# Attention row sums once per pair of steps: GpSimd adds two probability tiles, and the sums are folded to 128x16 by transfers before the reciprocal

## The chip, the cores and the metric

One core of one Trainium2 chip runs the whole program. Its engines are TensorE (PE, with its weight loads listed as PEld), VectorE (DVE), ScalarE (ACT), GpSimd (POOL) and SyncE (SP), which here only starts transfers. The metric is the device time of one execution in microseconds; the median of three runs is compared.

## The reference, cut to what matters

One transformer layer with adaptive layer norm on 2048 tokens of 512 channels: attention with 16 heads of 32 channels, then a gated feed-forward layer whose weights are packed 4-bit numbers.

```python
h = _layernorm(x, axis=-1) * (1 + ca) + sa
x = x + ga * _L0_attn_ref(h, w_qkv, b_qkv, w_out, b_out)
h = _layernorm(x, axis=-1) * (1 + cb) + sb
x = x + gb * _L0_ffn_ref(h, gate_up_packed, gate_up_scales, down_packed, down_scales)
# in _L0_attn_ref, q, k, v: [1, 16, 2048, 32]
attn = jnp.einsum('bhqd,bhkd->bhqk', q, k) * scale
attn = jnp.where(causal, attn, -jnp.inf)
attn = jax.nn.softmax(attn, axis=-1)
y = jnp.einsum('bhqk,bhkd->bhqd', attn, v)
```

## The kernel before

Phase A (layer norm, the projections to q, k, v) writes q, k and v to memory in HBM and ends some 200 us into the span. The attention follows, to about 767 us, and then the feed-forward layer in four chunks of 512 tokens. This case is about the attention.

The 16 heads are worked in NG = 4 groups of HG = 4 heads. In a group the queries come in NC = 4 chunks of C = 512, and for chunk c the keys come in 4(c+1) tiles of 128. One step is one (group g, chunk c, key tile k): 4 + 8 + 12 + 16 = 40 steps (NSTEP) in a group, 160 in all, listed in ROUND; START[g, c] is the step at which a chunk begins, so the chunks begin at steps 0, 4, 12, 24, then 40, 44, 52, 64, then 80, 84, 92, 104, then 120, 124, 132, 144. In the last four steps of a chunk the causal mask leaves 512, 384, 256 and 128 query columns (lo(c, k)).

In a step, PE makes the scores of four heads (sc_ps, three banks), ACT takes their exponentials into prob, and PE multiplies the probabilities of the step before with v (y_ps, values_product) and with a tile of ones (sum_ps, sums), which gives each query's sum of probabilities, the same 32 times over in the 32 partitions of a head. Softmax needs each query's maximum beforehand. So PE also makes "units" of scores with queries in the partitions (mx_ps, three banks), and DVE reduces each unit to its maximum. 640 units are spread by PLAN over the steps up to 142, four in a step (five or six in the first 21 steps). PE's order in a step is written out by hand: scores of two heads, a quarter of the units, the values product of the step before, a quarter, scores of two heads, a quarter, the sums of the step before, a quarter. DVE's order in a step is four parts, each with its quarter of the units first and then whatever else belongs there.

At the end of a chunk ACT copies y_ps and sum_ps to SBUF (copy_out). DVE takes the reciprocal of the 128x512 sums in four quarters and multiplies (normalize_heads, one step after the chunk's end). GpSimd sends the product to HBM (send). Beside that, DVE unpacks 24 pieces of 4-bit weights (decode, two instructions a piece) and GpSimd scales them: 16 pieces for the gate and up weights (unpack, one instruction), 8 for the down weights (unpack_down, three instructions and two transfers).

SP's queue holds everything that SyncE does, in order: in load(g) it waits for a step count and starts the seven loads of the next group's k, q and v, two steps apart, in steps 0 to 12, 40 to 52 and 80 to 92. A wait in this queue holds back all that stands behind it. The same holds for each engine's own queue.

## Time and profile before

| what | value |
|---|---|
| median of 3 runs | 1144.37 us (1143.95 to 1144.56) |
| the profiled execution, its own time | 1143.96 us |
| its span in the profile | 1142.2 us |
| busy over the span | PE 1026.6 us (90%), DVE 853.3 (75%), ACT 556.4 (49%), POOL 254.5 (22%) |

The span begins with the first instruction and ends with the last; the 1.8 us between it and the run's time lie outside. A busy share is a mean over stages with different limits, so the stages are looked at one by one below. PEclk is the clock that TensorE was granted, as a share of full speed: 1.00 is 2.4 GHz and 0.50 is 1.2 GHz.

### The profile page before, as it was taken

What the parts mean: (1) busy time and instruction counts of PE and PEld (TensorE: products, weight loads), DVE (VectorE), ACT (ScalarE), POOL (GpSimd) and SP (SyncE); (2) the same over time, 40 slices, a digit from 0 to 9 for tenths busy, and PEclk for the clock granted to TensorE, in tenths of its full rate; (3) what the DMA queues carried; (4) which work ended last, traced back from release to release, by engine and by line L of the source; (5) the groups of instructions that cost most, each with busy time, mean ns of one, the idle gap of its engine ahead of it and who ended that gap; (6) DMA issues with size and microseconds to landing.
All of it is one profiled execution on the core that took longest, in us unless ns stands there. A gap on an engine that the chain in (4) does not pass through costs nothing.

```text
span 1142.2 us, 28769 instructions
## 1 busy us (share of the span) xinstructions
PE 1026.6 (90%) x12112; PEld 562.7 (49%) x12112; DVE 853.3 (75%) x1463; ACT 556.4 (49%) x1052; POOL 254.5 (22%) x246
## 2 busy tenths in 40 slices
PE   3999976899997999999999999988998899899896
PEld 2888862443444444454344444443654555465354
DVE  6765666799779987799887986318778777877765
ACT  4221210655764667656576666664255234424533
POOL 0000000000232111125211140002433623543443
PEclk9999995899999999999999999999999999999998
DMA  9333259330123420146210210013001201200000
GB/s 316 124 122 129 83 166 191 76 91 24 44 66 79 111 73 24 29 101 176 62 38 27 86 57 3 10 43 133 4 7 37 74 1 37 73 0 0 16 23 37
DMA packets 46413, 79.81 MB, mean 70 GB/s; under 512 B 4562, under 2 KB 23506, under 8 KB 46162
## 3 DMA queue, kind: packets, MB, share of 16 engines
q1 hardware_dynamic: 37396, 51.19, 15.1%
q0 software_dynamic: 5296, 20.06, 5.7%
q10 hardware_dynamic: 3600, 6.82, 1.9%
q8 instruction: 92, 1.51, 0.6%
q14 instruction: 29, 0.24, 0.1%
HBM read 54.19 MB, written 23.86 MB: 68 GB/s over the span
## 4 chain that ended last, share of the span: by engine, by line
PE 53%; DVE 21%; ACT 5%; issue 4%; POOL 2%; DMA 1%; SPq 0%; DVEq 0%; ACTq 0%; POOLq 0%
DVE max_part L1134 8%; PE mx_ps L1350 8%; PE sc_ps L1402 8%; PE y_ps L1424 7%; PE sum_ps L1436 7%; DVE sums_sb L1153 4%; PE d_ps L1485 4%; PE d_ps L1486 3%; PE f_ps L1454 3%; PE acc_ps L1503 2%; PE acc_ps L1505 2%; PE acc_ps L1504 2%; DVE gu L1223 2%; ACT q_st L960 2%; PE a_ps L1485 1%
## 5 line engine op out<-in xcount | busy, mean ns | idle before, releaser
L1134 DVE TENSOR_REDUCE max_part<-mx_ps 128x1 f32<-128x512 f32 (+3 forms) x640 | 365.4, 604 | 89.1 <-PE mx_ps L1355 45.2
L971 ACT ACTIVATE prob<-sc_ps 128x512 f32<-128x512 f32 (+3 forms) x640 | 306.8, 533 | 202.0 <-PE sc_ps L1402 111.2
L1350 PE MATMUL mx_ps<-k_st,q_st 96*32 96x512 f16 (+3 forms) x2560 | 237.3, 363 | 39.3 <-DVE max_part L1134 22.7
L1223 DVE SCALAR_TENSOR_TENSOR gu<-d_ps,sc,gu 128x512 f32<-128x512 f32 x264 | 191.0, 747 | 66.7 <-PE d_ps L1486 63.3
L1402 PE MATMUL sc_ps<-q_st,k_st 97*32 97x512 f16 (+3 forms) x2560 | 187.9, 350 | 8.9 <-ACT q_st L960 8.0
L1350 PEld LDWEIGHTS mx_ps<-k_st,q_st 96*32 96x32 f16 x2560 | 73.9, 97 | 170.7 <-DVE max_part L1134 106.3
L1424 PE MATMUL y_ps<-prob,v_g 128*32 128x512 f32 (+3 forms) x1280 | 147.6, 532 | 2.3 <-ACT y L981 1.9
L1436 PE MATMUL sum_ps<-prob,ones 128*32 128x512 f32 (+3 forms) x1280 | 146.5, 528 | 0.0
L1000 ACT ACTIVATE gu<-a_ps,sc 128x512 f32<-128x512 f32 x88 | 60.5, 688 | 158.7 <-PE a_ps L1486 125.3
L1485 PE MATMUL d_ps<-h_hi_c,w_gu 128*128 128x512 f16 x264 | 103.0, 390 | 21.2 <-DVE gu L1223 20.4
L1402 PEld LDWEIGHTS sc_ps<-q_st,k_st 97*32 97x32 f16 x2560 | 68.5, 98 | 70.7 <-issue 22.8
L1486 PE MATMUL d_ps<-h_lo_c,w_gu 128*128 128x512 f16 x264 | 100.9, 382 | 0.0
L1503 PE MATMUL acc_ps<-w_dn,h_hi 128*128 128x512 f32 x176 | 96.4, 548 | 3.6 <-POOL h_lo L897 3.6
L891 POOL TENSOR_TENSOR h<-h,gu 128x512 f32<-128x512 f32 x43 | 55.6, 1294 | 116.7 <-DVE gu L1223 65.9
L897 POOL TENSOR_TENSOR h_lo<-h,h_hi 128x512 fp32r<-128x512 f32 x43 | 55.2, 1284 | 93.2 <-ACT h_hi L1015 93.2
L1485 PEld LDWEIGHTS d_ps<-h_hi_c,w_gu 128*128 128x128 f16 x264 | 25.5, 96 | 94.6 <-DVE gu L1223 54.7
L1505 PE MATMUL acc_ps<-w_dn,h_lo 128*128 128x512 f32 x176 | 69.5, 395 | 0.0
L1504 PE MATMUL acc_ps<-w_dn_lo_sb,h_hi 128*128 128x512 f32 x176 | 69.2, 393 | 0.0
L249 ACT ACTIVATE qf<-qk_ps,bias_qk 128x512 f32<-128x512 f32 x32 | 22.1, 690 | 88.6 <-PE qk_ps L429 88.0
L1355 PE MATMUL mx_ps<-mask_qk,identb 128*32 128x128 bf16 x1024 | 64.1, 231 | 0.0
L1153 DVE RECIPROCAL sums_sb<-sums_sb 128x128 f32<-128x128 f32 x64 | 59.8, 939 | 5.4 <-ACT sums_sb L984 5.4
L960 ACT CAST q_st<-sc_ps 1x512 f16<-1x512 f32 x64 | 36.9, 576 | 51.1 <-PE sc_ps L1385 49.4
(150 smaller groups left out, 1466.9 us busy)
## 6 DMA issues: line engine op xcount, KB each, us to landing
packed<-in_packed POOLq DMA_DIRECT2D x24, 352.0 KB, 3.5
qk_parts<-qs SPq DMA_DIRECT2D x32, 256.0 KB, 2.1
mod_w<-in_wmod ACTq DMA_DIRECT2D x6, 1024.0 KB, 7.1
k_st<-qk_parts SPq DMA_DIRECT2D x9, 512.0 KB, 5.0
q_st<-qk_parts SPq DMA_DIRECT2D x9, 512.0 KB, 4.9
v_rows<-vf SPq DMA_DIRECT2D x16, 256.0 KB, 2.0
v_g<-v_rows SPq DMA_DIRECT2D x4, 1024.0 KB, 6.8
y_cols<-y POOLq DMA_DIRECT2D x16, 256.0 KB, 2.7
```

Source lines behind the costliest of these rows:

```text
L971: nc.scalar.activation(prob[:, at % PR, j, lo(c, k):C], sc_ps[entry[0] % BR][:, lo(c, k):C], ACT.Exp).then_inc(prob_ready, 1)
L1134: nc.vector.reduce_max(max_part[:, t * HG + j, b:b + 1], mx_ps[n % XR][:, 0:bank_width(c, t, b)], X)\
L1153: nc.vector.reciprocal(sums_sb[:, cols], sums_sb[:, cols]).then_inc(recip_done, 1)
L1223: nc.vector.scalar_tensor_tensor(out=gu[:, o % 2, s, :], in0=d_ps[n % DB][:, :], scalar=sc_gu[:, s * IT + o, k:k + 1], in1=gu[:, o % 2, s, :],
L1350: last = nc.tensor.matmul(mx_ps[bank][strip, 0:w], q_st[s][0:ROWM, j, q0 + m * HD:q0 + (m + 1) * HD], k_st[s][0:ROWM, j, b * C:b * C + w], ...
L1402: last = nc.tensor.matmul(bank[strip, a:C], k_st[s][0:ROWM + 1, j, k * P + m * HD:k * P + (m + 1) * HD], q_st[s][0:ROWM + 1, j, c * C + a: ...
L1424: nc.tensor.matmul(y_ps[j * HD:(j + 1) * HD, a:C], v_g[g % 2][:, k, j * HD:(j + 1) * HD], prob[:, at % PR, j, a:C], start=(k == 0), stop=( ...
L1436: last = nc.tensor.matmul(sum_ps[j * HD:(j + 1) * HD, a:C], ones[:, :], prob[:, at % PR, j, a:C], start=(k == 0), stop=(k == STEPS[c] - 1) ...
L1485: nc.tensor.matmul(out[:, :], w_gu[:, k, cols], h_hi[:, k, :], start=True, stop=False)
L1486: nc.tensor.matmul(out[:, :], w_gu[:, k, cols], h_lo[:, k, :], start=False, stop=True)\
L1503: nc.tensor.matmul(acc_ps[r][:, :], h1_hi[:, t % HB, toks], w_dn[:, t, :], start=(t == 0), stop=False)
L1505: last = nc.tensor.matmul(acc_ps[r][:, :], h1_lo[:, t % HB, toks], w_dn[:, t, :], start=False, stop=(t == IT - 1))
```

## The change

- PE no longer sums each step. GpSimd adds the probabilities of two successive steps, head by head, in place (add_pair: four additions of up to 128x512 for each of 80 pairs), and PE sums the pair once, in the even step that begins four steps after the pair's first (LATE = 4). prob grows from 3 to 6 tiles. The semaphore step_done is replaced by values_done, pair_added and pair_done, and the waits of SP's loads are put on pair_done.
- ACT copies y at the chunk's end as before and the sums three steps into the next chunk. SP then writes the 128x512 sums to HBM and reads one row of each head back as 32x16, so that the 4 x 512 different sums fill a 128x16 tile (fold: one write, a wait, four reads). DVE inverts 128x16 instead of 128x512 (invert_sums). SP writes the result to HBM and reads it back spread over 32 partitions a head (spread: one write, a wait, four reads), and DVE multiplies (scale_heads). Counted from the step e at which the chunk has ended, these stand at e+3 (copy), e+4 (fold), e+7 (invert), e+6 (spread, on SP, which waits for the reciprocal), e+9 (scale) and e+10 (send).
- SP's program is written out step by step: in an iteration the load, if one is due, stands ahead of fold and spread.
- GpSimd gives the 16 scalings of gate and up weights and the 8 copies of the down weights' high parts to ACT (unpack, high_down), and keeps the rest (scale_down, low_down).
- y has a semaphore for each of its two buffers; bits is gone and the decode works in place.

```diff
-    BR, XR, PR = 3, 3, 3
+    BR, XR, PR = 3, 3, 6
+    LATE = 4
+    COPIED = 3
+    FOLD, TURN, SPREAD, SCALE, SEND = (COPIED + n for n in (1, 4, 3, 6, 7))
...
+            def load(g, n):
+                s = g % 2
+                if g > 1 or n:
+                    sp.wait_ge(pair_done, (max(0, g - 1) * NSTEP + PACE * n) // 2)
...
+            def fold(n):
+                sp.wait_ge(sums_copied, n + 2)
+                sp.dma_start(io["sums_row"][:, :], sums_sb[:, :]).then_inc(sums_out, 16)
+                sp.wait_ge(sums_out, 16 * n + 16)
+                for j in range(HG):
+                    sp.dma_start(folded[j * HD:(j + 1) * HD, :],
+                                 io["sums_row"][j * HD, :].rearrange("(i e) -> i e", i=HD)).then_inc(folded_loaded, 16)
+            def spread(n):
+                sp.wait_ge(recip_done, n + 1)
+                sp.dma_start(io["recip_row"].rearrange("j (i e) -> (j i) e", i=HD), folded[:, :]).then_inc(recip_out, 16)
+                sp.wait_ge(recip_out, 16 * n + 16)
+                sp.wait_ge(y_done, n + 1)
+                for j in range(HG):
+                    sp.dma_start(recip[j * HD:(j + 1) * HD, :], io["recip_row"][j, :].partition_broadcast(HD))\
+                      .then_inc(recip_loaded, 16)
...
+            for at in range(len(ROUND) + SPREAD + 1):
+                for g in range(1, NG):
+                    if (at - max(0, g - 1) * NSTEP) in range(0, 7 * PACE, PACE):
+                        load(g, (at - max(0, g - 1) * NSTEP) // PACE)
...
+                for (g, c), start in START.items():
+                    if at == start + STEPS[c] + FOLD:
+                        fold(g * NC + c)
+                    if at == start + STEPS[c] + SPREAD:
+                        spread(g * NC + c)
...
+            def add_pair(m):
+                g, c, k = ROUND[2 * m + 1]
+                a = lo(c, k)
+                pool.wait_ge(values_done, 2 * m + 1)
+                for j in range(HG):
+                    pool.wait_ge(prob_ready, HG * (2 * m + 1) + j + 2)
+                    nc.gpsimd.tensor_tensor(prob[:, 2 * m % PR, j, a:C], prob[:, 2 * m % PR, j, a:C],
+                                            prob[:, (2 * m + 1) % PR, j, a:C], ALU.add).then_inc(pair_added, 1)
+            def scale_down(n):
...
+                nc.gpsimd.tensor_tensor(down_val[:, :], values(n), down_scale[:, :], ALU.mult).then_inc(down_decoded, 1)
+            def low_down(n):
...
+                if is_down(n):
+                    scale_down(n)
+                for n in PIECES_AT[at - 1] if at else []:
+                    if is_down(n):
+                        low_down(n)
+                if at % 2:
+                    add_pair(at // 2)
...
+            def unpack(n):
+                act.wait_ge(masked, n + 1)
+                nc.scalar.activation(w_gu_all[:, g * GU + p * PW:g * GU + (p + 1) * PW], values(n), ACT.Copy,
+                                     scale=2.0 ** 14).then_inc(gu_decoded, 1)
+            def high_down(n):
+                act.wait_ge(down_decoded, d + 1)
+                nc.scalar.copy(w_dn_all[:, at:at + PW], down_val[:, :]).then_inc(down_hi_done, 1)
...
+            def invert_sums(n):
+                dve.wait_ge(folded_loaded, 16 * HG * (n + 1))
+                nc.vector.reciprocal(folded[:, :], folded[:, :]).then_inc(recip_done, 1)
+            def scale_heads(n):
+                dve.wait_ge(recip_loaded, 16 * HG * (n + 1))
+                dve.wait_ge(y_copied, n + 2)
+                nc.vector.tensor_tensor(y[:, n % NC % 2, :], y[:, n % NC % 2, :], recip[:, :], ALU.mult).then_inc(y_done, 1)
...
-                if at:
-                    sums(at - 1)
+                if at % 2 == 0 and at >= LATE:
+                    sums((at - LATE) // 2)
```

## Rows read from the trace of the kernel before

**Rows 1.** The page: busy time of each engine, share of the span.
```profile
PE 1026.6 (90%) x12112; PEld 562.7 (49%) x12112; DVE 853.3 (75%) x1463; ACT 556.4 (49%) x1052; POOL 254.5 (22%) x246
```

**Rows 2.** Busy time by chunk of the attention; columns as in the first line.
```profile
core 0: us, PE busy (x) PEld busy (x) DVE busy (x) ACT busy (x) POOL busy (x), PEclk, DMA share, GB/s
222.84:253.78 30.94, 28.99 (x576) 13.00 (x569) 29.15 (x52) 17.93 (x39) 0.55 (x1) 1.00 0.31 79
...
441.28:496.60 55.32, 53.58 (x1008) 24.59 (x1004) 44.15 (x81) 37.56 (x76) 7.99 (x9) 1.00 0.11 33
496.60:510.22 13.62, 11.79 (x268) 6.15 (x260) 13.59 (x24) 7.00 (x20) 4.81 (x6) 1.00 0.53 133
...
715.22:766.62 51.40, 49.92 (x604) 22.89 (x600) 12.40 (x21) 32.52 (x66) 1.05 (x2) 1.00 0.02 6
sum 556.62, PE 524.65 PEld 249.59 DVE 438.95 ACT 353.16 POOL 101.66; mean PE 32.79 PEld 15.60 DVE 27.43 ACT 22.07 POOL 6.35
```

**Rows 3.** PE in order of time in a full step: start, length, line, tile, count.
```profile
561.97 0.61 PE L1402 MATMUL sc_ps<-q_st,k_st 97*32 97x512 f16 x8
562.40 0.39 PE L1350 MATMUL mx_ps<-k_st,q_st 96*32 96x512 f16 x4
562.62 1.03 PE L1436 MATMUL sum_ps<-prob,ones 128*32 128x512 f32 x8
563.48 0.39 PE L1350 MATMUL mx_ps<-k_st,q_st 96*32 96x512 f16 x4
```

**Rows 4.** DVE, then ACT, in the same step, in order of time.
```profile
561.72 0.58 DVE L1119 TENSOR_SCALAR bits<-packed,shift 128x704 int32<-128x704 int32 x1
562.22 1.32 DVE L1134 TENSOR_REDUCE max_part<-mx_ps 128x1 f32<-128x512 f32 x2
563.45 0.52 DVE L1124 TENSOR_SCALAR code<-bits 128x704 int32<-128x704 int32 x1
```
```profile
562.41 1.09 ACT L971 ACTIVATE prob<-sc_ps 128x512 f32<-128x512 f32 x2 [0.65 <-PE sc_ps L1402]
```

**Rows 5.** The page's costliest groups: the reciprocal's line (busy us, mean ns).
```profile
L1153 DVE RECIPROCAL sums_sb<-sums_sb 128x128 f32<-128x128 f32 x64 | 59.8, 939 | 5.4 <-ACT sums_sb L984 5.4
```

**Rows 6.** Transfers by line: queue, count, KB each, median us from issue to landing.
```profile
k_st<-qk_parts SPq DMA_DIRECT2D x9, 512.0 KB, 5.0
q_st<-qk_parts SPq DMA_DIRECT2D x9, 512.0 KB, 4.9
v_rows<-vf SPq DMA_DIRECT2D x16, 256.0 KB, 2.0
...
shift<-in_shifts SPq DMA_DIRECT2D x1, 0.5 KB, 2.3
```

**Rows 7.** Two transfers in flight together: issue on SP's and POOL's queues, then landing.
```profile
380.88 0.30 SPq L740 DMA_DIRECT2D q_st<-qk_parts  x1
```
```profile
381.38 0.58 POOL L864 DMA_DIRECT2D y_cols<-y  x1 [6.28 <-DVE y L1157]
```
```profile
q_st<-qk_parts SPq DMA_DIRECT2D x1, 512.0 KB, 5.0
```
```profile
y_cols<-y POOLq DMA_DIRECT2D x1, 256.0 KB, 5.0
```

**Rows 8.** DVE in order of time at the gates of step 40.
```profile
351.98 1.97 DVE L1165 TENSOR_TENSOR gab<-gab,gate_rows 128x512 f32<-128x512 f32 x1
353.88 1.48 DVE L1166 TENSOR_SCALAR gate_rows<-gate_rows 128x512 f32<-128x512 f32 x1
355.28 1.66 DVE L1168 CAST sc<-sc 128x88 f32<-128x88 f16 x1
```

**Rows 9.** PE behind these: idle time in brackets; then its granted clock.
```profile
357.60 0.44 PE L1350 MATMUL mx_ps<-k_st,q_st 96*32 96x512 f16 x4 [4.72 <-DVE max_part L1134]
```
```profile
357.90:361.20 3.30, 3.30 (x40) 1.28 (x36) 2.86 (x5) 0.92 (x2) 0.00 (x0) 0.50 0.32 109
```

**Rows 10.** POOL and DVE side by side, in order of time.
```profile
317.08 1.53 POOL L832 TENSOR_TENSOR down_val<-code,down_scale 128x704 f32<-128x704 f16 x1 [0.94 <-DVE code L1124]
```
```profile
317.48 0.69 DVE L1134 TENSOR_REDUCE max_part<-mx_ps 128x1 f32<-128x512 f32 x1 [0.22 <-PE mx_ps L1350]
```

**Rows 11.** POOL's groups by shape: busy us, mean ns.
```profile
L891 POOL TENSOR_TENSOR h<-h,gu 128x512 f32<-128x512 f32 x43 | 55.6, 1294 | 116.7 <-DVE gu L1223 65.9 <-ACT h L1007 50.8
...
L904 POOL TENSOR_TENSOR ht_c<-ht_c,x 128x512 f32<-128x512 f32 x15 | 20.8, 1420 | 7.6 <-DVE ht_c L1260 7.6
L842 POOL TENSOR_TENSOR down_lo<-down_val,w_dn 128x704 fp32r<-128x704 f32 x8 | 13.6, 1697 | 1.0 <-DMA w_dn_lo<-down_lo 0.4
...
L832 POOL TENSOR_TENSOR down_val<-code,down_scale 128x704 f32<-128x704 f16 x8 | 12.2, 1530 | 5.9 <-DVE code L1124 5.9
```

More of the change, by code:

```diff
@@ L747, in _ @@
-            for g in range(1, NG):
-                load(g)
+                if g > 1 or n:
+                    sp.wait_ge(pair_done, (max(0, g - 1) * NSTEP + PACE * n) // 2)
+                if n == 6:
+                    sp.dma_start(v_g[s][:, :, :], io["v_rows"][:, g * P:(g + 1) * P].rearrange("(t p) d -> p t d", p=P))\
+                      .then_inc(v_loaded[s], 16)
+                else:
+                    stack, tile, parts, loaded = ((k_st, g + KT, (0, 1, 0), k_loaded),
+                                                  (q_st, g, (0, 0, 1), q_loaded))[n % 2]
+                    sp.dma_start(stack[s][n // 2 * HD:(n // 2 + 1) * HD, :, :],
+                                 io["qk_parts"][tile, parts[n // 2]].rearrange("(j d) s -> d j s", j=HG))\
+                      .then_inc(loaded[s], 16)
@@ L1076, in _ @@
                 if k == 0 and at:
-                    copy_out(*ROUND[at - 1][:2])
+                    copy_values(g * NC + c - 1)
+                if k == COPIED and at > COPIED:
+                    copy_sums(g * NC + c - 1)
+                for n in PIECES_AT[at]:
+                    if is_down(n):
+                        high_down(n)
+                    else:
+                        unpack(n)
                 for row in ROWS_AT[at]:
@@ L1291, in chunk @@
                         tail_norm(i - 1, (0, 1))
[L1292 to L1293 removed]
+                    if first and o == 2:
+                        invert_sums(NG * NC - 1)
+                    if first and o == 4:
+                        scale_heads(NG * NC - 1)
                     if not last and o == NORM_AT:
@@ L1311, in _ @@
                     for (g, c), start in START.items():
-                        if at == start + STEPS[c] + DELAY - 1:
-                            normalize_heads(g, c, part)
+                        if at == start + STEPS[c] + TURN and part == 0:
+                            invert_sums(g * NC + c)
+                        if at == start + STEPS[c] + SCALE and part == 0:
+                            scale_heads(g * NC + c)
                     for n in PIECES_AT[at] if part % 2 == 0 else []:
@@ L1423, in values_product, with sums @@
                 for j in range(HG):
-                    nc.tensor.matmul(y_ps[j * HD:(j + 1) * HD, a:C], v_g[g % 2][:, k, j * HD:(j + 1) * HD],
-                                     prob[:, at % PR, j, a:C], start=(k == 0), stop=(k == STEPS[c] - 1),
-                                     tile_position=(0, j * HD))
-            def sums(at):
-                g, c, k = ROUND[at]
+                    last = nc.tensor.matmul(y_ps[j * HD:(j + 1) * HD, a:C], v_g[g % 2][:, k, j * HD:(j + 1) * HD],
+                                            prob[:, at % PR, j, a:C], start=(k == 0), stop=(k == STEPS[c] - 1),
+                                            tile_position=(0, j * HD))
+                last.then_inc(values_done, 1)
+            def sums(m):
+                g, c, k = ROUND[2 * m]
                 a = lo(c, k)
+                pe.wait_ge(pair_added, HG * (m + 1))
                 if k == 0:
@@ L1436, in sums @@
                     last = nc.tensor.matmul(sum_ps[j * HD:(j + 1) * HD, a:C], ones[:, :],
-                                            prob[:, at % PR, j, a:C], start=(k == 0), stop=(k == STEPS[c] - 1),
+                                            prob[:, 2 * m % PR, j, a:C], start=(k == 0), stop=(k == STEPS[c] - 2),
                                             tile_position=(0, j * HD))
-                last.then_inc(step_done, 1)
+                last.then_inc(pair_done, 1)
             def out_product(i, t):
@@ L1554, in _ @@
             values_product(len(ROUND) - 1)
-            sums(len(ROUND) - 1)
+            for m in range((len(ROUND) - LATE) // 2, len(ROUND) // 2):
+                sums(m)
             for f in range(KT):
                 transposes(0, f)
-            pe.wait_ge(decoded, NPIECE + 2)
+            pe.wait_ge(gu_decoded, NPIECE - NG * DOWN_PIECES)
             pe.wait_ge(down_hi_done, NG * DOWN_PIECES)
```

179 lines of the change are left out of this document (79 added, 100 removed).

## The prediction

> **What bounds the kernel now.** I read the page first: PE is busy 90% of the span, DVE 75% [rows 1]. A mean over three stages says little about a change in one, so next came the busy times by chunk, cut at ACT's copies of y [rows 2]. The attention takes 556.6 us of the span, with PE busy 524.7 and DVE 439.0. In the long chunks PE sets the pace: steps 65 to 80 take 55.3 us with PE busy 53.6, DVE 44.2, ACT 37.6. In the four-step chunks DVE does: 13.59 of 13.62 us. So two engines bound the attention in turn, with little between them.
>
> The order in time inside a full step shows what a piece is worth, by the distance from start to start, since the lengths of PE's rows overlap [rows 3]: two heads' scores 0.43, a unit 0.22, the four sums 0.86 us. DVE takes 0.66 for a unit, 2.6 to 2.7 a step; ACT takes 0.55 for an exponential, 2.2 a step [rows 4]. A full step of 2 x 0.44 + 4 x 0.22 + 2 x 0.86 = 3.5 us is PE's.
>
> Then I looked for what happens when DVE is held up, since the change puts two new waits for transfers into DVE's queue. The trace has one such case: at step 40 three instructions keep DVE from its units for 4.9 us (351.98 to 356.87) [rows 8]. PE, with three banks for units, runs dry and stands idle 4.72 us, and after it resumes its granted clock is 0.50, 1.2 GHz, for 3.3 us (357.9 to 361.2) [rows 9]. So a hold on DVE is paid almost in full by PE, and about 3.3 / 2 = 1.65 us more for the clock.
>
> **The change, part by part.** *Sums once per pair.* By columns, the masked steps of a chunk cost 0.86 + 0.65 + 0.43 + 0.22 = 2.16 us. Before: 96 full steps x 0.86 + 16 x 2.16 = 117.1 us [rows 3]. After: 48 x 0.86 + 16 x (0.86 + 0.43) = 61.9. PE is relieved of 55.2 us.
>
> *Reciprocals.* 64 x 0.94 = 60 us leave DVE [rows 5], and 16 of 128x16 come (an estimate by columns from the same row plus a start: about 0.25 each). Where PE sets the pace that is hidden. In the three four-step chunks that DVE binds, the chunk falls to PE's 11.8 - 0.9 + 0.3 = 11.2 instead of 12.7 [rows 2]: 3 x 1.5 = 4.5 us more. Steps 5 to 12 (DVE 29.15 of 30.94) give 0.8 more. In the last chunk, without units, PE's step would fall to 2.17 us and ACT's 2.18 takes over: 0.5 us back. **Gain: 55.2 + 4.5 + 0.8 - 0.5 = 60 us.**
>
> *SP's queue.* This is the part I think decides. load(g, n) of iteration b + 2n (b = 0, 40, 80) waits for pair_done of b/2 + n, which includes pair b/2 + n - 1. Its sums are made by PE in step b + 2n + 2. So SP, in these iterations, stands two to three steps behind its own numbering. Behind the wait stand fold and spread. The chunk that ends at e = 4: fold in iteration 8 waits for step 10's sums, DVE wants the folded sums in step 11; spread in iteration 10 waits for step 12's, DVE wants the result in step 13. The same holds for e = 40 (fold after step 46, wanted in 47; spread after 48, wanted in 49), e = 44 (50/51, 52/53), e = 80 and e = 84: ten places, five folds and five spreads, each issued just before it is needed.
>
> What one costs, with T the end of those sums on PE. Fold: wake 0.1, the 512 KB load first, landing 5.1 after its issue [rows 6], the sums' write 0.5 behind it (y_cols, issued 0.5 us after a load, landed 5.0 later, 0.5 after the load, where a transfer of its size takes 2.0 alone [rows 6, 7]), wake 0.1, four issues at 0.3, the last of which starts 0.9 later [rows 7], landing 2.3 (the smallest transfer, rows 6): T + 9.0; inverted at T + 9.25. DVE reads a unit (0.66, 0.1 for the signal) and PE may go on. PE alone would have got to the unit that needs this bank at T + 4 x 0.43 + 0.86 + 4 x 0.22 less rounding, some 3.3 us; this step has no sums. It waits 9.25 + 0.77 - 3.3 = 6.7 us. Spread: 0.1 + 4.9 + 0.5 + 0.1 + 0.9 + 2.0, and 0.7 for the product (a 128x512 pass over SBUF as the reduction in rows 10): 9.2 + 0.77 - 3.3 = 6.6. Ten: 5 x 13.3 = 66 us, and 10 x 1.65 = 16 for the clock [rows 9]. **Cost 82 us.** Ends: if the loads ahead delay nothing, fold is 0.1 + 0.3 + 2.0 + 0.1 + 0.9 + 2.0 = 5.4 and the wait 3.1, the spread's 3.6, in all 34 with no drop of the clock; if the transfers go strictly one behind the other (5.1 + 2.0, and twice the time at the lower clock), 85 + 33 = 118. I take the middle because rows 7 show such a transfer finishing with the load, not before it.
>
> For the other ten chunks in the loop SP is on time: the sums are copied at about e + 4.1, the fold takes 5.4 us or 1.8 steps, wanted at e + 7.3. The spread has two steps, 6.1 us, against 5.4. Nothing, with a sliver to spare.
>
> *DVE's waits for GpSimd.* The rows of step 40 show this too: each of the three instructions overlapped GpSimd's scaling of a piece, and the 128x512 product took 1.97, where a reduction of that size beside the same GpSimd instruction took its usual 0.69 [rows 8, 10]. So units are safe, and the 48 decode instructions (0.58 and 0.52 [rows 4]) are not: GpSimd will be adding 5.2 of each 6.1 us (4 x 1.294 [rows 11]), and the mean rest of an addition is 0.65, so 48 x 0.85 x 0.65 = 26 us on DVE. In the long chunks DVE has that room (44.2 - 3.8 + 4 x 1.1 = 44.8 of 49.3). I take 6 us for bunching; ends 0 and 26. The Trainium skill says the same of these instructions (SBUF — State Buffer, Who interferes with whom: a VectorE instruction with two SBUF inputs or in a two-port mode and a GpSimd instruction shut each other out for the whole instruction, tensor_reduce never). By that rule alone, with the waits on the path throughout, the sum would be 20 us higher; the trace agrees with the rule on both halves, but not that all of it is on the path.
>
> *GpSimd's load.* A pair of full steps has 2 x 3.46 - 0.86 = 6.1 us, the additions take 5.2. A down piece still costs GpSimd 1.53 + 1.70, two issues of 0.58 and some 0.6 of waits, 5.0 us [rows 7, 11]. In steps 24 to 35 that is 31 + 15 = 46 us of work in 36.6: up to 10 late, of which 1.5 steps, 4.6 us, are covered by LATE. And ACT's copy of the high part waits for scale_down behind those additions, with the next exponentials queued behind it. I take 8 us for the eight pieces; ends 2 and 25 (half of them fall among SP's stops, where GpSimd catches up). The gating of the output weights and the bias (16 instructions of at most 1.3 us in steps 124 to 134, between pairs) make it late again: 2 us, ends 0 and 8. The 16 scalings moved to ACT, some 0.75 each by columns, are hidden in the long chunks (ACT 37.6 of 55.3 us). The feed-forward layer does not change but for four reciprocals less in its first chunk, counted at nothing.
>
> **Sum.** -60 + 82 + 6 + 8 + 2 = +38. The profiled execution took 1143.96 us, its span 1142.2, and it lies 0.4 under the median of 1144.37: 1144.4 + 38, rounded up, **1183 us**. All low ends: -60 + 34 + 0 + 2 + 0 = -24; all high ends: -55 + 118 + 26 + 25 + 8 = +122.
>
> **The rivals.** (1) *The transfers are quick and the change wins.* If a write behind a load starts at once, each of the ten stops costs PE 3.1 to 3.6 us and, idle for less than in rows 9, it may keep its clock. Then -24 to about -5: 1120 to 1140 us. For it: y_cols in rows 7 is one case and on another queue. Against it: even alone each chain needs two dependent transfers after T, and DVE has about 2 us. The point that decides is 44 us for the ten, 4.4 a stop: below it the kernel is faster. (2) *GpSimd sets the pace.* If an addition takes 1.42 (as one group in rows 11) or more, a pair takes 5.7 of 6.1 us and every down piece and gated tile comes through to PE: some 20 us on top, 1203. (3) *DVE's waits for GpSimd lie on the path*, 26 instead of 6: 1203 too. (4) *PE's gain isn't one*, because DVE's 2.7 a step plus decoding follows close behind PE's 3.05: losing a third of it makes 1203. For (2) to (4): the margins are under 1 us a pair. Against: rows 2 leave each of them room over a whole chunk.
>
> **How the numbers follow.** Forecast, slower by SP's stops with small change around: 0.68. Rival 1: 0.17, of which 0.03 so near to 44 us that nothing is seen. Rivals 2, 3 and 4: 0.05 each, all slower. So faster by over 0.2% 0.14, within 0.2% (about what a measurement of this kernel can tell) 0.03, slower 0.83. The forecast's own range is 1150 to 1222; to leave out no more than 2 in 10 the range takes in the upper part of rival 1: 1136 to 1222.
>
> **What would show it.** Right: in the changed profile DVE idles for 5 us or more before the 128x16 reciprocal and before the product, waiting for folded and recip, five times each near steps 11, 13, 47 to 53 and 87 to 93, PE idles behind it waiting for a unit's bank, and its clock is 0.50 after it; SP's writes of sums start right after a load. The sums' busy time halves; long chunks away from the stops (steps 65 to 80) take about 49 us instead of 55. Wrong: these idle times are under 3 us; or PE's longest waits are for pair_added (GpSimd's additions), or ACT's for scale_down; or the long chunks don't get shorter.

## The result, and the profile after

The changed kernel takes 1258.48 us (median of four, 1257.62 to 1260.08), beside 1144.16 us before on the same chip: a ratio of 1.1, 95% interval 1.0987 to 1.1013. The forecast was 1183 with 1222 as its upper end. So the direction was right and the size was not: +114 us where +38 was predicted. The profiled execution's span is 1256.8 us, against 1142.2.

The page of the changed kernel, busy time by engine, answers to [rows 1]:

```profile
PE 1026.7 (82%) x11472; PEld 552.6 (44%) x11472; DVE 845.7 (67%) x1415; ACT 567.7 (45%) x1076; POOL 556.9 (44%) x541
```

PE is busy just as long as before, though it makes half the sums (of 1280 such matmuls, 640 are left). Their line before, and then after:

```profile
L1436 PE MATMUL sum_ps<-prob,ones 128*32 128x512 f32 (+3 forms) x1280 | 146.5, 528 | 0.0
```
```profile
L1509 PE MATMUL sum_ps<-prob,ones 128*32 128x512 f32 (+1 forms) x640 | 84.6, 604 | 2.8 <-POOL prob L857 2.8
```

Busy time does not tell work from clock. The chunks of the attention after the change, cut as in [rows 2] and with the same columns (the granted clock is the third figure from the end):

```profile
222.99:259.85 36.86, 27.94 (x536) 13.03 (x532) 26.59 (x48) 18.11 (x40) 15.53 (x16) 0.91 0.26 66
...
395.65:445.05 49.40, 29.04 (x464) 12.46 (x460) 21.75 (x42) 19.23 (x42) 17.11 (x19) 0.77 0.36 80
...
496.98:547.82 50.84, 48.31 (x940) 22.84 (x936) 42.45 (x78) 39.32 (x79) 39.52 (x37) 1.00 0.16 47
547.82:562.77 14.95, 11.62 (x244) 7.05 (x240) 10.68 (x19) 7.71 (x21) 10.20 (x12) 0.89 0.35 88
562.77:625.45 62.68, 33.53 (x468) 13.75 (x464) 30.61 (x43) 19.40 (x42) 26.14 (x29) 0.69 0.34 83
...
824.79:873.76 48.97, 46.57 (x551) 20.95 (x544) 10.35 (x18) 31.78 (x65) 36.29 (x33) 1.00 0.05 18
sum 650.77, PE 509.97 PEld 230.21 DVE 423.73 ACT 356.25 POOL 397.91; mean PE 34.00 PEld 15.35 DVE 28.25 ACT 23.75 POOL 26.53
```

Where nothing stands in the way, the change does what it was costed for: the long chunk at 496.98 takes 50.8 us, at full clock, where it took 55.3 [rows 2]. The chunks that follow a group's end are the ruin, the second of them most: 62.7 us with PE busy for 33.5 of them at a granted clock of 0.69. Summed over windows of 1 us from ACT's first copy of y to its last, PE's time in the attention splits into work (busy time times granted clock), idle time and clock (busy time times what the clock lacks). Before: 510.3 + 31.7 + 1.7 = 543.8 us. After: 461.2 + 140.8 + 48.8 = 650.8. So the change took 49.1 us of work from PE and gave it 109.1 us of idle time and 47.1 us of slow clock. The feed-forward layer and the rest take the other 7.6.

Three kinds of wait make up most of the idle time. The first is SP's queue. SP's issues around one such place in the changed kernel, in order of time:

```profile
416.94 0.32 SPq L761 DMA_DIRECT2D q_st<-qk_parts  x1
417.30 0.43 SPq L777 DMA_DIRECT2D recip_row<-folded  x1
422.12 1.69 SPq L781 DMA_DIRECT2D recip<-recip_row  x4
```

DVE there and one place before, in order of time (idle time and what ended it in brackets):

```profile
410.93 0.25 DVE L1220 RECIPROCAL folded<-folded 128x16 f32<-128x16 f32 x1 [6.82 <-DMA folded<-sums_row]
...
425.38 0.69 DVE L1226 TENSOR_TENSOR y<-y,recip 128x512 f32<-128x512 f32 x1 [6.99 <-DMA recip<-recip_row]
```

PE behind these two, and its granted clock in the stretch after the second (columns as in the chunks above):

```profile
411.78 0.62 PE L1421 MATMUL mx_ps<-k_st,q_st 96*32 96x512 f16 x4 [4.63 <-DVE max_part L1204]
...
427.23 0.62 PE L1421 MATMUL mx_ps<-k_st,q_st 96*32 96x512 f16 x4 [7.33 <-DVE max_part L1204]
```
```profile
427.23:430.50 3.27, 3.27 (x40) 1.47 (x44) 2.46 (x5) 1.91 (x5) 1.97 (x3) 0.50 0.22 41
```

The write of the reciprocals is issued 0.36 us behind a 512 KB load, and the reads that wait for it start 4.82 us later, so the write lands about when such a load does [rows 6, 7]. DVE stands for 7 us, PE runs out of banks for units, and it comes back at 1.2 GHz (0.50) for over 3 us. There are ten such stops, between 4.22 and 7.72 us, 65.9 us together: five before folded sums, 6.1 us in the mean, and five before spread reciprocals, 7.1.

Two things stand ahead of the write in SP's queue, the load's wait and the load itself. In the kernel with the loads later (below), where neither does, the write of the reciprocals lands 1.4 us after its issue (median). By that, as an estimate, some 3.4 of the 7 us are the load's and the rest is SP standing at the load's wait. No run parts the two.

The second kind is not a wait for a semaphore. It lies inside DVE's instructions. DVE in order of time at two places:

```profile
344.33 5.45 DVE L1226 TENSOR_TENSOR y<-y,recip 128x512 f32<-128x512 f32 x1 [0.62 <-DMA recip<-recip_row]
...
568.24 8.69 DVE L1214 TENSOR_SCALAR max<-row_max 128x16 f16<-128x16 f32 x1
```

GpSimd at the same two places:

```profile
339.34 9.89 POOL L857 TENSOR_TENSOR prob<-prob 128x512 f32<-128x512 f32 x8
...
568.26 1.53 POOL L867 TENSOR_TENSOR down_val<-code,down_scale 128x704 f32<-128x704 f16 x1
569.74 4.92 POOL L857 TENSOR_TENSOR prob<-prob 128x512 f32<-128x512 f32 x4
574.61 0.58 POOL L886 DMA_DIRECT2D down_scale<-in_down_scales  x1
575.21 1.68 POOL L880 TENSOR_TENSOR down_lo<-down_val,w_dn 128x704 fp32r<-128x704 f32 x1
```

PE behind them:

```profile
350.44 0.62 PE L1421 MATMUL mx_ps<-k_st,q_st 96*32 96x512 f16 x4 [4.97 <-DVE max_part L1204]
...
576.99 0.63 PE L1456 MATMUL sc_ps<-ident,max 128*1 128x128 f16 x16 [5.22 <-DVE max L1214]
```

A scaling of y that takes 0.69 us elsewhere takes 5.45, and ends when a run of eight additions on GpSimd does (349.23, then 349.78). A conversion of 16 numbers a partition, 0.17 us elsewhere, takes 8.69: through scale_down, four additions, the issue of a transfer and low_down, to 576.93 where low_down ends at 576.89. No row of GpSimd in there shows idle time in brackets; each addition does have a wait for its probabilities before it, but these were ready.

Not every such instruction waits so long. DVE's scalings, conversions, decodings and gate instructions in the attention took over 0.1 us more than their usual time in the kernel without additions in 25 cases; in seven of these they were held over four to six GpSimd instructions, in the others over one or two. Some of the short ones lie inside a run. One conversion, and GpSimd beside it:

```profile
686.68 1.32 DVE L1214 TENSOR_SCALAR max<-row_max 128x16 f16<-128x16 f32 x1
```
```profile
684.22 4.98 POOL L857 TENSOR_TENSOR prob<-prob 128x512 f32<-128x512 f32 x4 [2.21 <-PE y_ps L1495]
```

The third addition ends at 687.97, the conversion at 688.00, and the fourth addition follows at 687.92 without idle time in brackets. What lets DVE in here and not at 569.74 is not shown.

The third kind is ACT behind GpSimd. The waits of the changed kernel, engine by engine (us in total, times, longest us):

```profile
DVE folded L1220 <- DMA folded<-sums_row: 37.0, 6, 8.0
DVE y L1226 <- DMA recip<-recip_row: 36.2, 7, 7.4
ACT w_dn L1046 <- POOL down_val L867: 33.3, 8, 11.2
PE sc_ps L1473 <- ACT prob L1013: 25.2, 29, 3.5
```

ACT's copy of the high part of a w_down piece (L1046) waits for scale_down, which stands behind the additions in GpSimd's queue, and the next exponentials wait in ACT's queue behind it.

Last, one stop in the feed-forward layer, on SP, DVE and PE in order of time:

```profile
900.12 1.70 SPq L781 DMA_DIRECT2D recip<-recip_row  x4
902.02 0.40 SPq L785 DMA_DIRECT2D xy<-y_cols  x1
```
```profile
907.25 0.43 DVE L1244 CAST y_hi<-xy 128x512 fp32r<-128x512 f32 x1 [6.47 <-DMA xy<-y_cols]
```
```profile
909.13 0.61 PE L1558 MATMUL d_ps<-h_hi_c,w_gu 128*128 128x512 f16 x1 [7.13 <-DVE gu L1291]
```

The load of y for the second chunk of 512 tokens stands in SP's queue behind the folding of the attention's last chunk.

### The profile page after: what moved, and what is told of

It reads as the page before. It is cut to its first block, busy times and chain, and to the rows that moved or that the text cites. A ratio compares the mean times of both kernels' runs of the same rounds, so it can differ in the third digit from the quotient of the medians.

```text
span 1256.8 us, 28011 instructions
## 1 busy us (share of the span) xinstructions
PE 1026.7 (82%) x11472; PEld 552.6 (44%) x11472; DVE 845.7 (67%) x1415; ACT 567.7 (45%) x1076; POOL 556.9 (44%) x541
## 3 DMA queue, kind: packets, MB, share of 16 engines
q1 hardware_dynamic: 48148, 59.85, 16.1%
## 4 chain that ended last, share of the span: by engine, by line
PE 44%; DVE 14%; POOL 7%; issue 7%; DMA 7%; ACT 5%; SPq 1%; DVEq 0%; ACTq 0%; POOLq 0%
PE mx_ps L1421 7%; PE y_ps L1495 6%; PE sc_ps L1473 6%; DVE max_part L1204 4%; PE sum_ps L1509 4%; PE d_ps L1558 4%; POOL prob L857 4%; PE d_ps L1559 3%; PE f_ps L1527 3%; PE acc_ps L1576 2%; DMA recip_row<-folded 2%; PE acc_ps L1578 2%; PE acc_ps L1577 2%; DVE y L1226 2%; DMA sums_row<-sums_sb 2%
## 5 line engine op out<-in xcount | busy, mean ns | idle before, releaser
L1204 DVE TENSOR_REDUCE max_part<-mx_ps 128x1 f32<-128x512 f32 (+3 forms) x640 | 361.7, 604 | 128.5 <-PE mx_ps L1421 65.3
L857 POOL TENSOR_TENSOR prob<-prob 128x512 f32<-128x512 f32 (+2 forms) x320 | 331.2, 1065 | 178.9 <-PE y_ps L1495 138.5
L1013 ACT ACTIVATE prob<-sc_ps 128x512 f32<-128x512 f32 (+3 forms) x640 | 301.0, 534 | 221.8 <-PE sc_ps L1473 132.3
L1473 PE MATMUL sc_ps<-q_st,k_st 97*32 97x512 f16 (+3 forms) x2560 | 204.2, 371 | 40.2 <-ACT prob L1013 25.2
L1495 PE MATMUL y_ps<-prob,v_g 128*32 128x512 f32 (+3 forms) x1280 | 161.2, 579 | 2.7 <-ACT y L1023 1.8
L1473 PEld LDWEIGHTS sc_ps<-q_st,k_st 97*32 97x32 f16 x2560 | 71.4, 102 | 125.4 <-ACT prob L1013 57.9
L1558 PE MATMUL d_ps<-h_hi_c,w_gu 128*128 128x512 f16 x264 | 103.1, 391 | 26.1 <-DVE gu L1291 25.3
L927 POOL TENSOR_TENSOR h<-h,gu 128x512 f32<-128x512 f32 x43 | 55.6, 1292 | 123.8 <-DVE gu L1291 63.4
L933 POOL TENSOR_TENSOR h_lo<-h,h_hi 128x512 fp32r<-128x512 f32 x43 | 55.2, 1284 | 93.2 <-ACT h_hi L1077 93.2
L1509 PE MATMUL sum_ps<-prob,ones 128*32 128x512 f32 (+1 forms) x640 | 84.6, 604 | 2.8 <-POOL prob L857 2.8
L1002 ACT CAST q_st<-sc_ps 1x512 f16<-1x512 f32 x64 | 36.8, 575 | 64.1 <-PE sc_ps L1456 62.7
## 6 DMA issues: line engine op xcount, KB each, us to landing
k_st<-qk_parts SPq DMA_DIRECT2D x9, 512.0 KB, 5.5
q_st<-qk_parts SPq DMA_DIRECT2D x9, 512.0 KB, 4.9
```

Of the source, the lines that this page charges most:

```text
L857: nc.gpsimd.tensor_tensor(prob[:, 2 * m % PR, j, a:C], prob[:, 2 * m % PR, j, a:C], prob[:, (2 * m + 1) % PR, j, a:C], ALU.add).then_inc(p ...
L1013: nc.scalar.activation(prob[:, at % PR, j, lo(c, k):C], sc_ps[entry[0] % BR][:, lo(c, k):C], ACT.Exp).then_inc(prob_ready, 1)
L1204: nc.vector.reduce_max(max_part[:, t * HG + j, b:b + 1], mx_ps[n % XR][:, 0:bank_width(c, t, b)], X)\
L1473: last = nc.tensor.matmul(bank[strip, a:C], k_st[s][0:ROWM + 1, j, k * P + m * HD:k * P + (m + 1) * HD], q_st[s][0:ROWM + 1, j, c * C + a: ...
L1495: last = nc.tensor.matmul(y_ps[j * HD:(j + 1) * HD, a:C], v_g[g % 2][:, k, j * HD:(j + 1) * HD], prob[:, at % PR, j, a:C], start=(k == 0), ...
L1509: last = nc.tensor.matmul(sum_ps[j * HD:(j + 1) * HD, a:C], ones[:, :], prob[:, 2 * m % PR, j, a:C], start=(k == 0), stop=(k == STEPS[c] - 2),
```

## The experiments

The theory after the result: three separate causes, each with a price of its own. SP's stops; DVE held through whole runs of additions; ACT behind scale_down. The rival: the waits cover one another, so that removing one only lengthens the next. All times are medians; the kernel before had 1143.8 to 1144.4 us beside them, and ratios are to it.

### The loads later in SP's queue

```diff
-                    if (at - max(0, g - 1) * NSTEP) in range(0, 7 * PACE, PACE):
-                        load(g, (at - max(0, g - 1) * NSTEP) // PACE)
+                    if (at - LATER - max(0, g - 1) * NSTEP) in range(0, 7 * PACE, PACE):   # LATER = 3
+                        load(g, (at - LATER - max(0, g - 1) * NSTEP) // PACE)
```

> The k, q and v loads stand three turns later in SP's queue, behind the folded reads of the chunk that ended and not ahead of them; all else is as in the changed kernel. Theory (three separate causes of the lost time): the ten stops at the first chunks of a pair of heads, 65.9 us of TensorE idle in the changed kernel's trace, go, and with them the some 25 us that its clock lost in the stretches around them: about 1168 us, 1160 to 1185, with the 5 us waits of L1226 and the waits of ACT's L1046 still there. Rival (the waits hide one another: what DVE does not wait for on SP it waits for on GpSimd, whose run of additions is then in full course): 1230 us or more.

1179.69 us (ratio 1.0314, 1.0285 to 1.0344): 78.8 us less than the changed kernel. The ten stops are gone. The waits of this kernel's DVE, and the line of the scaling of y (shortest, median and longest in ns, first and last start):

```profile
DVE y L1227 <- DMA recip<-recip_row: 3.4, 4, 2.3
```
```profile
L1227 DVE TENSOR_TENSOR y<-y,recip x16: 676/701/5706, 253.3 to 841.5; 128x512 f32<-128x512 f32 x16
```

PE's idle time in the attention falls from 140.8 to 83.2 us and its clock loss from 48.8 to 26.8. The longest scaling still takes 5.7 us. So SP's stops are one cause. Of their 65.9 us, 57.6 are gone from the idle time; the other waits grew into 8 us of their place.

### The additions in turn

```diff
                 pool.wait_ge(values_done, 2 * m + 1)
+                if scaled_down[0]:
+                    pool.wait_ge(down_decoded, scaled_down[0])
                 for j in range(HG):
                     pool.wait_ge(prob_ready, HG * (2 * m + 1) + j + 2)
+                    if m or j:
+                        pool.wait_ge(pair_added, HG * m + j)
...
             def scale_down(n):
+                pool.wait_ge(pair_added, HG * pairs[0])
```

Here `pairs[0]` is the number of pairs queued so far, and `scaled_down[0]` that of scaled pieces.

> Each addition on GpSimd waits for the semaphore of the one before it, so that no two stand back to back in its pipe; the same holds between scale_down and the additions. Theory (a DVE instruction with two inputs waits as long as GpSimd's additions follow each other without a gap, through four to eight of them): the 5 us waits of L1226 and of the 128x16 form of L1214 fall to at most one addition, 1.3 us; some 28 us of TensorE idle and some 8 us of clock go, about 1223 us, 1210 to 1235. Rival (the waits have another cause, such as the order of the queues or the port itself however the additions are spaced): L1226 keeps its mean of about 2.0 us and the time stays at 1258 or rises by 320 gaps of some 0.1 us on GpSimd.

1232.23 us (1.0744, 1.0705 to 1.0784): 26.3 us less than the changed kernel, though GpSimd only waits more. The scaling's line in this kernel:

```profile
L1236 DVE TENSOR_TENSOR y<-y,recip x16: 680/692/1724, 270.9 to 894.9; 128x512 f32<-128x512 f32 x16
```

The longest falls from 5.70 us to 1.72, its own 0.69 and not quite one addition. That is the theory's number, and it is not a matter of the queues' order, which is as it was.

### The high part later in ACT's queue

```diff
                 for n in PIECES_AT[at]:
-                    if is_down(n):
-                        high_down(n)
-                    else:
+                    if not is_down(n):
                         unpack(n)
+                for n in PIECES_AT[at - 1] if at else []:
+                    if is_down(n):
+                        high_down(n)
...
-                for n in PIECES_AT[at - 1] if at else []:
+                for n in PIECES_AT[at - 2] if at >= 2 else []:
                     if is_down(n):
                         low_down(n)
```

> ACT's high_down of a w_down piece stands one step later in ACT's queue, and GpSimd's low_down one step later too, so that scale_down has a step more before ACT waits for it. Theory (ACT stands behind a late scale_down and TensorE behind ACT's exponentials): ACT's eight waits at L1046, 33.3 us, go, and of TensorE's idle some 20 us with 8 to 10 us of clock: about 1230 us, 1220 to 1240. Rival (the waits of DVE and SP set these steps anyway): 1258 us, within 5 us.

1250.63 us (1.0927, 1.0905 to 1.0949). The theory's range was missed; the 7.8 us gained are nearer to the rival. ACT's wait went, from 33.3 to 2.4 us, but DVE's grew. The waits of this kernel, and its scaling of y and conversion of maxima by shape (busy us, mean ns):

```profile
ACT w_dn L1046 <- POOL down_val L867: 2.4, 4, 1.3
```
```profile
L1227 DVE TENSOR_TENSOR y<-y,recip 128x512 f32<-128x512 f32 x16 | 36.0, 2250 | 35.6 <-DMA recip<-recip_row 35.5
L1215 DVE TENSOR_SCALAR max<-row_max 128x16 f16<-128x16 f32 x16 | 24.9, 1558 | 0.6
```

In the changed kernel their means were 2032 and 1206 ns. Here the rival was right in part: what PE no longer waited for on ACT it waited for on DVE, which was held by GpSimd. PE's waits for the exponentials in the attention fell from 25.2 to 8.5 us, those for DVE's units and maxima rose from 98.3 to 118.0. If so, the same edit must be worth more where the additions stand in turn:

> The changed kernel with additions in turn and with high_down and low_down a step later, SP's loads where they were. Theory (a later high_down gave only 8 us by itself because DVE's waits for runs of additions grew to 2.25 us a scaling; without runs it gives the 19 that it gave where the loads stand later): 1232 less 19, about 1213 us, 1205 to 1220. Rival (it gives 8 us wherever SP's stops remain, since these steps are late anyway): 1224 us, or more.

1209.14 us (1.0557, 1.0539 to 1.0575): 23.1 us less than with the turns alone.

### No additions

```diff
-                    nc.gpsimd.tensor_tensor(prob[:, 2 * m % PR, j, a:C], prob[:, 2 * m % PR, j, a:C],
-                                            prob[:, (2 * m + 1) % PR, j, a:C], ALU.add).then_inc(pair_added, 1)
...
+                for e in range(2):
+                    b = lo(c, k + e)
...
+                        last = nc.tensor.matmul(sum_ps[j * HD:(j + 1) * HD, b:C], ones[:, :],
+                                                prob[:, (2 * m + e) % PR, j, b:C], start=(k + e == 0),
+                                                stop=(k + e == STEPS[c] - 1), tile_position=(0, j * HD))
```

> GpSimd adds nothing; TensorE sums both steps of a pair in the pair's last step, over ones, as before the change. The output is the reference's. All else, the folding by transfers too, is as in the changed kernel. Theory (three causes): TensorE's work rises by the 49 us at full clock that the pairs saved, and the waits for GpSimd go, 28 us of DVE's and 20 of ACT's as TensorE idle with some 18 us of clock: about 1240 us, 1225 to 1255. Rival (only SP's stops matter, and the waits for GpSimd cover one another): 1258 + 49, about 1300 us.

1251.71 us (1.094, 1.0922 to 1.0959), in the theory's range. PE's work is back at 511.6 us, and yet the kernel is 7 us faster than with the additions: among SP's stops they cost more than they save. The longest scaling of y here takes 0.69 us.

### The edits together, and one left out at a time

In the next kernels SP also spreads the last chunk's reciprocals behind the loads for the feed-forward layer, and the 7.13 us stop there is gone. All edits together:

> The changed kernel with all of it together: loads three turns later, additions in turn, high_down and low_down a step later, and SP's folding of the last chunk's sums behind the loads that the feed-forward layer needs. Theory (three separate causes, and the saving of the pair sums is real): from the 1179.7 us with the later loads go some 7 us for the last chunk's folding, some 26 for the turns (the changed kernel gained 26 from them alone) and up to 20 for ACT's waits: 1115 to 1140 us, below the 1143.8 us of the kernel before. Rival (one wait takes the other's place, as the run with high_down alone later suggests): not under 1144 us.

1126.32 us (0.9861, 0.9835 to 0.9888): 1.4% faster than the kernel before, the fastest kernel here. Without the turns:

> Loads three turns later, high_down and low_down a step later, the last chunk's folding behind the feed-forward loads; the additions follow each other as they come. Theory (DVE's waits for runs of additions stay and are worth some 26 us): 1155 to 1170 us, some 25 us above the run that has the turns too. Rival (with SP and ACT out of the way GpSimd is no longer late, its additions no longer stand in runs, and turns have nothing to give): within 5 us of the run that has the turns too.

1170.95 us (1.0232, 1.0215 to 1.0249), a little over the theory's range. The turns are worth 44.6 us here, against 26.3 in the changed kernel; that SP's stops gave GpSimd time to catch up there would explain it, but no run shows it alone. DVE, GpSimd and PE of this kernel at its worst place, in order of time:

```profile
326.22 10.70 DVE L1229 TENSOR_TENSOR y<-y,recip 128x512 f32<-128x512 f32 x1
```
```profile
326.57 9.80 POOL L859 TENSOR_TENSOR prob<-prob 128x512 f32<-128x512 f32 x8
```
```profile
337.57 0.62 PE L1424 MATMUL mx_ps<-k_st,q_st 96*32 96x512 f16 x4 [9.51 <-DVE max_part L1207]
```

Without the later high part:

> Loads three turns later, additions in turn, the last chunk's folding behind the feed-forward loads; high_down stays in its step. Theory (the turns are worth here what they were worth in the changed kernel): 1179.7 less 7 less 26, about 1147 us, 1138 to 1155. Rival (the gaps between the additions make GpSimd late for ACT and TensorE, which e2 did not show while SP's stops gave it time): 1165 us or more.

1145.38 us (1.0017, 1.0004 to 1.003), as the theory gave it; the later high part is worth 19.1 us.

### How long a run holds DVE

Only every second, or every fourth, addition waits for the one before it; all else as with the edits together.

```diff
-                    if m or j:
+                    if j % 2 == 0 and (m or j):     # and j % 4 == 0
                         pool.wait_ge(pair_added, HG * m + j)
```

With runs of two:

> As the run with all of it together, but only every second addition waits for the one before it, so runs of two stand back to back. Theory (a DVE instruction waits to the end of a run of additions): the longest L1227-form scaling of y takes at most 0.68 us of its own and two additions of 1.26, 3.2 us, against 1.9 with turns for each and 10.7 with none; time 1126 to 1140 us. Rival (any turn at all lets DVE in at the next addition, or the runs' length does not matter): longest wait as with turns for each, 1.9 us, and 1126 us.

With runs of four:

> As the run with all of it together, but only the first addition of a pair of steps waits for the last of the pair before, so runs of four stand back to back. Theory: the longest scaling of y takes 0.68 and four additions of 1.26, 5.7 us; time 1140 to 1160 us, between 1126 with turns for each and 1171 with none. Rival: longest 1.9 us and 1126 us.

1129.37 us (0.987, 0.9852 to 0.9887) with runs of two and 1134.69 us (0.9927, 0.9909 to 0.9944) with runs of four. The second came out 5 us below the theory's range: one wait in four additions, with those at scale_down, gives back 36.3 of the 44.6 us. The waits follow the runs' length, and one place shows it side by side. DVE with a turn for each addition, in the kernel with all edits, where the four additions start at 601.01 and take 5.54 us:

```profile
600.99 1.34 DVE L1227 TENSOR_SCALAR max<-row_max 128x16 f16<-128x16 f32 x1
```

DVE and GpSimd with runs of two:

```profile
605.12 2.56 DVE L1227 TENSOR_SCALAR max<-row_max 128x16 f16<-128x16 f32 x1
```
```profile
605.14 5.14 POOL L867 TENSOR_TENSOR prob<-prob 128x512 f32<-128x512 f32 x4
```

and with runs of four:

```profile
604.98 4.98 DVE L1227 TENSOR_SCALAR max<-row_max 128x16 f16<-128x16 f32 x1
```
```profile
605.00 4.92 POOL L867 TENSOR_TENSOR prob<-prob 128x512 f32<-128x512 f32 x4
```

The same conversion meets the same four additions: with a turn for each, they hold it for one of them, 1.34 us; cut in two by a wait, for two, 2.56 us; uncut, to the end of all four. Over all its 16 executions the longest is 1.58 us with turns for each, 2.56 with twos, 4.98 with fours and 8.67 with none. The 1.58 is a conversion behind scale_down, which takes 1.53; the kernel of the next section that adds nothing has one of 1.58 too. The longest scaling of y, for which both theories gave a number, came out shorter. With twos it is 1.53 us, where 3.2 were expected and turns for each have 1.89: none of the 16 was held for two whole additions. With fours it is 4.05, where 5.7 were expected: it began in the second of the four.

### What the folding costs by itself, and what the additions are worth

> The folding by transfers without the additions: GpSimd adds nothing, TensorE sums both steps of a pair as before the change; loads three turns later, and the last chunk's folding behind the feed-forward loads. The output is the reference's. Theory (the folding costs only what it delays in SP's queue; the run without additions had 99.8 us of TensorE idle in attention, of which SP's ten stops were 66, and the rest is what the kernel before had too): 1140 to 1155 us. Rival (the waits behind GpSimd's scale_down belong to the folding's DVE order, or the gains do not add up): about 1251.7 less 79 less 7, 1166 us, or more.

1164.21 us (1.0188, 1.0169 to 1.0207): the theory's range was missed, and something in the folding's version costs 20 us although SP is clear and GpSimd adds nothing. PE's waits named ACT, so the high part was put a step later here too:

> The folding by transfers without the additions (TensorE sums both steps of a pair; the output is the reference's), loads three turns later, the last chunk's folding behind the feed-forward loads, and now high_down and low_down a step later. Theory (what the folding alone cost, 1164 against 1144 us, is ACT behind GpSimd's scale_down at the pieces of w_down, since the trace there has 26 us of such waits and TensorE 24 us of idle behind ACT's exponentials): 1142 to 1150 us; and the additions with turns are then worth some 20 us net, not the 49 of TensorE's work that they save. Rival (the folding itself, by DVE's order or its transfers): 1160 us or more.

1141.77 us (0.9977, 0.9967 to 0.9988), just under the theory's range. PE's wait for ACT's exponentials without that edit, and with it:

```profile
PE sc_ps L1473 <- ACT prob L1013: 23.8, 24, 3.5
```
```profile
PE sc_ps L1474 <- ACT prob L1013: 5.9, 17, 0.9
```

So ACT stood behind scale_down even where GpSimd adds nothing. The folding without the additions, with the scalings that the change moved to ACT, gains 2.4 us once SP and ACT are in order (1.4 to 3.8 by the interval). The additions, in turn, gain another 15.4, where the theory had some 20. PE's busy line in the kernel with all edits, and two of its waits in the attention:

```profile
PE 987.1 (88%) x11472; PEld 539.6 (48%) x11472; DVE 818.8 (73%) x1415; ACT 567.5 (50%) x1076; POOL 571.5 (51%) x541
```
```profile
PE mx_ps L1434 <- DVE max_part L1217: 13.4, 18, 3.4
PE sum_ps L1522 <- POOL prob L867: 10.7, 8, 2.8
```

PE's time in the attention, from windows of 1 us as above:

| kernel | us | PE work at full clock | idle | clock |
|---|---|---|---|---|
| before | 543.8 | 510.3 | 31.7 | 1.7 |
| changed | 650.8 | 461.2 | 140.8 | 48.8 |
| loads later | 571.5 | 461.5 | 83.2 | 26.8 |
| additions in turn | 624.0 | 461.7 | 123.8 | 38.5 |
| high part later | 642.2 | 458.8 | 139.2 | 44.2 |
| in turn, high part later | 604.8 | 461.3 | 109.8 | 33.7 |
| no additions | 642.6 | 511.6 | 99.8 | 31.2 |
| all edits, no turns | 569.2 | 461.2 | 84.7 | 23.3 |
| all edits, fours | 533.7 | 463.0 | 56.4 | 14.3 |
| all edits | 525.4 | 463.6 | 52.1 | 9.7 |
| all edits, no additions | 542.6 | 512.0 | 23.9 | 6.7 |

## Why the prediction was right in direction and wrong in size

One way through the runs splits the +114.3 us: the later loads 78.8; from there to the kernel with turns and the last chunk's folding put off 34.3, about 7 of it the feed-forward stop and 27 the turns; the high part 19.1; and what is left then lies 17.8 below the kernel before. 78.8 + 34.3 + 19.1 - 17.8 is the 114.3, but for rounding. Another order would give other shares (the turns 26 to 45, the high part 8 to 23), since the waits hide each other in part.

Set against the terms of the sum, the 76 us between +38 and +114 are 42 from the gain (60 in the sum, 17.8 left once the three causes are gone), 21 from DVE's waits for GpSimd (27 for 6), 9 from GpSimd's load (19 for 8 and 2) and 7 from the feed-forward layer, less 3 from SP's queue (79 for 82). So two steps failed. The larger is the gain: PE's relief was counted as time, and what the additions themselves cost PE was put at nothing. The other is the size of DVE's waits for GpSimd.

- *Sums once per pair* was sound as far as PE's work goes: 49.1 us at full clock, where 55.2 were worked out from distances of starts.
- *Reciprocals* was high: of the 5.3 us from chunks that DVE sets, less 0.5, the folding by itself showed 2.4 in all.
- *SP's queue* held: ten places, 65.9 us of idle time for 66 (folds 6.1 for 6.7, spreads 7.1 for 6.6). That the later loads then gave back 78.8 us for 82 is in part luck: the idle time fell by 57.6 only, and the clock's share by 22.0, where 16 were costed. The term's high end of 85 comes to some 82 by its own numbers, 1.5 us more for each stop; nothing hangs on it. Rival 1 falls with that: the ten had a mean of 6.6 us of idle time alone, where it needed less than 4.4 with the clock.
- *DVE's waits for GpSimd* is the second step that failed: "the mean rest of an addition is 0.65, so 48 x 0.85 x 0.65 = 26 us on DVE [...] I take 6 us for bunching; ends 0 and 26". Three things were off. A wait can last through a run of additions, not only one addition's rest. The instructions concerned are not only the 48 decodings: the scaling of y and the conversion of the maxima wait too, and PE waits behind those directly. Beside the kernel without additions the changed kernel's 48 decodings took 6.4 us longer in all (32.5 against 26.1), where 26 were worked out; its 16 scalings took 21.5 longer (32.5 against 11.0) and its 16 conversions 14.6 (19.3 against 4.7). That the decodings' 6.4 is near the 6 in the sum is luck. And it lies on the path: the turns alone are worth 26 to 45 us. Its half on the units held, DVE's reductions kept their mean of 604 ns.
- What the additions cost even in turn was in no term; this is the first step that failed. With all edits, from the kernel without additions to that with them, PE loses 48.4 us of work and gets back 28.2 of idle time and 3.0 of clock. By the two traces PE's waits in these stretches grow by 9.3 us for the additions themselves (the rest of the 10.7 above comes after the last copy of y), by 13.1 for ACT (24.8 against 11.7) and by 5.0 for DVE (16.1 against 11.1). Part of ACT's share is its copy of y: it waits 9.8 us in three places until an earlier chunk's y, which GpSimd sends, is out, and 0.7 without the additions. No run takes these shares apart by cause.
- *GpSimd's load* was named rightly and sized low: 8 us in the sum, 19 to 23 where DVE's waits did not cover it. Of what was to show the forecast wrong, ACT's waits for scale_down were there (33.3 us), and PE's for pair_added were not (2.8).
- The *feed-forward layer* "counted at nothing" cost 7 us. The reciprocals in its first chunk were considered, but not the queue behind them: load_y comes after the spreading on SP.
- *The clock*: 16 us for the ten stops, 47 in all. In the table it rises with the idle time, though not strictly (1.7 with 31.7, 6.7 with 23.9), so it was low for every idle time that was not in the sum.
- The rivals 2 and 3 were put as alternatives to the forecast, each 20 us on top. Rival 3 happened with it, and at more than its price. Of rival 2 the condition did not hold, since a 128x512 addition took 1.29 us in the mean where it needed 1.42, but its consequence did: down pieces came through to PE. The sum of all high ends, +122, would have held the result; the range stopped at 1222, +78, for which no sum is given, and the chances took the rivals one at a time.

## What to carry to other kernels

Give a helper engine's instructions a gap. Where VectorE has short instructions on the path that can be shut out by GpSimd, GpSimd work that falls behind can turn into an unbroken run, and here a wait on its own last instruction between two of them gave back 26 to 45 us for a few lines. Before queueing a small dependent transfer, read the same queue for a wait or a large transfer just ahead: moving the loads, with their waits, three turns later was worth 79 us. Work taken off the busiest engine is not yet time: of 48 us of PE's work that the additions saved, 15 were left even at their best. And when several costs are each "small with a bound", count them as coming together: the one cause (GpSimd late) moved three of the terms at once.

## What the runs showed of the hardware

A conversion of 16 numbers a partition on DVE, 0.17 us alone, takes 1.34, 2.56 and 4.98 us as the GpSimd additions that it meets stand alone, in twos and in fours, and up to 8.69 in a longer run. In these places GpSimd does not give way between two instructions that follow without idle time; a wait for its own last instruction lets DVE in, and one such wait makes four additions 5.14 us instead of 4.92. The issue of a transfer between two instructions did not (574.61 above). It is not without exception: the conversion at 686.68 got in after one addition. The Trainium skill (SBUF — State Buffer, Who interferes with whom) says that of the two the one that issues second blocks until the first has finished; with turns the traces agree, 1.34 us beside an addition and 1.58 beside a scale_down of 1.53, and the longer runs go beyond it, since DVE waits for instructions that GpSimd starts after it began to wait. Being first did not always help: the scaling of y listed at 326.22 starts 0.35 us before GpSimd's run at 326.57 and still ends after it, at 336.92. With runs of four, one that starts at 319.55, before additions that start at 319.98, takes its own 0.68 us. What parts the two is not shown.

PE's granted clock after three of its stops in the changed kernel, of 1.99, 2.69 and 4.97 us (columns as in the chunks):

```profile
314.00:317.00 3.00, 3.00 (x60) 1.28 (x61) 2.27 (x6) 2.48 (x6) 2.66 (x4) 1.00 0.26 66
332.70:335.70 3.00, 3.00 (x36) 1.21 (x40) 1.25 (x2) 1.95 (x5) 3.00 (x3) 0.70 0.03 5
350.50:353.50 3.00, 3.00 (x24) 0.85 (x28) 2.78 (x7) 0.00 (x0) 0.16 (x1) 0.50 0.21 87
```

The first cost no clock, the second about 0.9 us and the third 1.5 of the 3 us shown. In all the slow clock took 48.8 us from the changed kernel's attention, beside 1.7 before: 47.1 for 109.1 of added idle time.
